# Last expert phase of a macaron layer: both token halves in 39 shared blocks, inputs fetched block by block

### What does this kernel compute?

```python
x = x + 0.5 * ffn(layernorm(x), router_w, w1, w2)     # x: 4 x 512 tokens of 128 values, f32
x = x + attn(layernorm(x), Qw, Kw, Vw)                # causal, one head
x = x + 0.5 * ffn(layernorm(x), router_w, w1, w2)

def ffn(x, router_w, w1, w2):                         # 8 experts, 128 -> 512 -> 128
    probs = softmax(x @ router_w.T)
    topv, topi = top_k(probs, 2)
    topv = topv / (topv.sum(-1) + 1e-9)
    cw = (one_hot(topi, 8) * topv[..., None]).sum(1)
    h = gelu(einsum("td,edh->teh", x, w1))
    y = einsum("teh,ehd->ted", h, w2)
    return einsum("te,ted->td", cw, y)
```

### What was edited?

The last phase takes the form of the first: `BLOCKS` falls from (39, 46) to (39, 39), and 9 blocks of the first half (`sure_end`) are run before the others. The normalised rows are stored to DRAM as they lie (`xn_rows2`, one plain DMA for each half), the one-hot matmuls write two tables (the token of each row of a block, and the number of the pick, 1 or 2), and POOL fetches each block by one indirect DMA. A row of a block that no pick owns gets a row of its own ahead of the others in `final_rows`. The scatters of normalised rows, the filling of their table, the second copies and the packed loads go. POOL also normalises the last half (DVE did), and issues the later 30 fetches in turns with the final stores of the pack four earlier. Both loads of final rows come after all blocks. PE takes no new pack's first product until the second half's table is there (`waits_for_rows`).

```diff
-BLOCKS = (SHARED_BLOCKS, GROUPS * MAX_BLOCKS)
-PHASE_STARTS = (0, SHARED_BLOCKS, sum(BLOCKS))
+PHASE_STARTS = (0, SHARED_BLOCKS, 2 * SHARED_BLOCKS)
-APART_PACKS = [1, 2] + [PACK] * 10 + [2, 1]
+LAST_PHASE_PACKS = [1, 2, 3, 3] + [1, 2, 3, 4, 4] + [4, 4, 3, 2, 2, 1]
+SURE_PACKS, FIRST_DONE_PACKS = (5, 4), (12, 9)
+        THIRD_ROWS_BESIDE = 4
+        THIRD_PIECES = (0, 1, 2, 5, 6)
+        RETURNS_BEHIND = 4
...
@@ sync
+            def store_rows(r):
+                g = r % GROUPS
+                sp.wait_ge(xn_ready, r * GT)
+                sp.dma_start(xn_rows2[g * GT * P:(g + 1) * GT * P, :].rearrange("(p t) d -> p t d", p=P), xn[g][:]
+                             ).then_inc(xn_stored[r], 16)
...
-            sp.wait_ge(scattered[0], 16 * TOP * GT)
-            load(PACKS)
-            load(PACKS + 1)
-            for n in range(PACKS + 2, ALL_PACKS):
-                if n == LAST_PACKS:
-                    sp.wait_ge(scattered[1], 16 * TOP * GT)
-                if n == THIRD_LOADED_BEFORE:
-                    sp.wait_ge(third_returned, 16 * MAX_BLOCKS)
-                    load_final(0)
-                load(n)
+            store_rows(2)
+            store_rows(3)
...
+            sp.wait_ge(returned[0], 16 * MAX_BLOCKS)
+            load_final(0)
             for t in range(0, GT, 2):
                 store_out(t)
+            sp.wait_ge(returned[1], 16 * (SHARED_BLOCKS - MAX_BLOCKS))
             load_final(1)
@@ gpsimd
             def gather_in(n):
+                m = 0 if n < PACKS else 1
+                if n == m * PACKS:
+                    pool.wait_ge(xn_stored[GROUPS * m], 16)
+                    pool.wait_ge(rows_known, 3 * m + 1)
+                if n == PACKS:
+                    pool.wait_ge(xT_ready, PACKS)
+                if n == sure_end(m):
+                    pool.wait_ge(xn_stored[GROUPS * m + 1], 16)
+                    pool.wait_ge(rows_known, 3 * m + 3)
+                tokens = (xn_rows, xn_rows2)[m][0:(GT if n < sure_end(m) else TILES) * P, :]
                 for c in blocks_of(n):
+                    b = c - PHASE_STARTS[m]
                     pool.indirect_dma_start(
+                        xb[:, b, :], None, tokens,
+                        bass.IndirectOffsetOnAxis(ap=row_in[m][:, b:b + 1], axis=0)).then_inc(x_fetched[n], 16)
...
-            scatter(2)
-            for n in range(PACKS, PACKS + RETURNED_AHEAD):
+            for n in range(PACKS, sure_end(1)):
+                gather_in(n)
+            normalise_rows(3)
+            for n in range(PACKS, sure_end(1) - 1):
                 store_final(n)
-            scatter(3)
-            for n in range(PACKS + RETURNED_AHEAD, ALL_PACKS):
+            for n in range(sure_end(1), ALL_PACKS):
+                gather_in(n)
+                if n - RETURNS_BEHIND >= sure_end(1) - 1:
+                    store_final(n - RETURNS_BEHIND)
+            for n in range(ALL_PACKS - RETURNS_BEHIND, ALL_PACKS):
                 store_final(n)
@@ vector
+            def route_third():
+                yield from pick(2)
+                yield from scale_shifted(2)
+                yield from place_first(2)
+                yield from slots_of_picks(2)
+                yield from experts_of(PHASE_STARTS[1], SURE_BLOCKS, seg_end[:, 0:E], 2)
+                yield True
+                yield from one_hot(2)
+                dve.wait_ge(rows_written, 3)
+                yield from following(v.tensor_copy(row_so_far[:].rearrange("p c n -> p (c n)"), row_ps[:, 0:2 * MAX_BLOCKS]))
+                v.tensor_copy(row_in[1][:, 0:SURE_BLOCKS], row_so_far[:, 0, 0:SURE_BLOCKS]).then_inc(rows_known, 1)
+                yield True
+                yield from final_rows_of(row_so_far[:, 0, 0:SURE_BLOCKS], row_so_far[:, 1, 0:SURE_BLOCKS], 0, SURE_BLOCKS)
+                yield from leave_for_second()
+                yield True
...
-            attend(1, lambda u: None)
+            attend(1, lambda u: next_part(third_route) if u in THIRD_PIECES else None)
...
             def beside_last(s):
-                if s < MAX_BLOCKS:
+                if s == 0:
+                    rest(rstd_of(GT, GT))
+                elif 2 <= s < SURE_BLOCKS + 2:
                     next_part(pieces)
-                if s in LAST_COMBINES:
-                    combine(2, pair_of(LAST_COMBINES.index(s)))
+                elif s > 1:
+                    next_part(late_gates)
...
+            expert_phase(1, beside_last, rows_ended)
+            for g in range(GROUPS):
+                for q in range(GT // 2):
+                    combine(GROUPS + g, pair_of(q))
@@ tensor
+                    waits_for_rows = m and n == sure_end(m) - 1
...
+                    if waits_for_rows:
+                        for j in range(len(blocks_of(n))):
+                            second_product(n, j)
+                        rows(3)
+                        turn(n + 1)
```

More of the change, by code:

```diff
@@ L83, in macaron @@
         slots_out = nc.dram_tensor("slots_out", (SHARED_BLOCKS * P, D), F32).ap()
+        xn_rows2 = nc.dram_tensor("xn_rows2", (TILES * P, D), F32).ap()
+        UNOWNED = SHARED_BLOCKS * P
         ROWS = TOP * GT * P
-        final_rows = nc.dram_tensor("final_rows", (GROUPS * ROWS + MAX_BLOCKS * P, D), F32).ap()
-        WIDE = D + 1
-        slots_in = [nc.dram_tensor(f"slots_in{g}", (MAX_BLOCKS * P, WIDE), F32).ap() for g in range(GROUPS)]
+        final_rows = nc.dram_tensor("final_rows", (UNOWNED + GROUPS * ROWS, D), F32).ap()
         w1_sb, w2_sb = sb("w1_sb", [P, E * H]), sb("w2_sb", [P, E * H])
@@ L150, in macaron @@
         in_block = sb("in_block", [P, TOP * GT, LATER_BLOCKS])
-        block_rows16 = sb("block_rows16", [P, TOP * GT, LATER_BLOCKS], F16)
+        block_rows16 = sb("block_rows16", [P, TOP * GT, 2, LATER_BLOCKS], F16)
         at_row16 = sb("at_row16", [P, TOP * GT, P], F16)
-        row_in, row_so_far = sb("row_in", [P, SHARED_BLOCKS], I32), sb("row_so_far", [P, MAX_BLOCKS])
-        past = sb("past", [1, MAX_BLOCKS, E - 1])
+        row_in = [sb(f"row_in{m}", [P, SHARED_BLOCKS], I32) for m in range(2)]
+        row_so_far = sb("row_so_far", [P, 2, MAX_BLOCKS])
+        row_known_f, code_known_f = sb("row_known_f", [P, LATER_BLOCKS]), sb("code_known_f", [P, LATER_BLOCKS])
+        final_f, final_row = sb("final_f", [P, LATER_BLOCKS]), sb("final_row", [P, SHARED_BLOCKS], I32)
+        past = sb("past", [1, SURE_BLOCKS, E - 1])
         past_seg = sb("past_seg", [1, LATER_BLOCKS, SEGMENTS - 1])
         expert_f, seg_no = sb("expert_f", [1, LATER_BLOCKS]), sb("seg_no", [1, LATER_BLOCKS], I32)
[L157 to L163, removed]
+        expert_at = sb("expert_at", [1, PHASE_STARTS[2]], I32)
+        xb = sb("xb", [P, SHARED_BLOCKS, D])
+        y_last = sb("y_last", [P, SHARED_BLOCKS, D])
         xT_pack = [sb(f"xT_pack{k}", [P, PACK * P]) for k in range(2)]
@@ L207, in macaron @@
         xn_ready = sem("xn_ready")
-        xn_stored = [sem(f"xn_stored{g}") for g in range(GROUPS)]
+        xn_stored = [sem(f"xn_stored{r}") for r in range(2 * GROUPS)]
         one_hots, rows_written, rows_known = sem("one_hots"), sem("rows_written"), sem("rows_known")
@@ L216, in macaron @@
         slotted, routed = sem("slotted"), sem("routed")
[L217 to L220, removed]
+        finals_known = sem("finals_known")
+        returned = [sem(f"returned{g}") for g in range(GROUPS)]
         final_loaded = [[sem(f"final_loaded{g}_{q}") for q in range(GT // 2)] for g in range(GROUPS)]
-        scattered = [sem(f"scattered{g}") for g in range(GROUPS)]
         gathered = [[sem(f"gathered{g}_{t}") for t in range(GT)] for g in range(GROUPS)]
-        x_fetched = [sem(f"x_fetched{n}") for n in range(PACKS)]
-        x_loaded = [sem(f"x_loaded{k}") for k in range(PACK_BUFS)]
+        x_fetched = [sem(f"x_fetched{n}") for n in range(ALL_PACKS)]
         y_stored = [sem(f"y_stored{k}") for k in range(PACK_BUFS)]
@@ L300, in pack_of, with sure_end @@
             return max(n for n in range(ALL_PACKS) if PACK_STARTS[n] <= c)
-        def group_of_pack(n):
-            return 0 if n < LAST_PACKS else 1
         def rows_of_pack(n):
[L308 to L313, removed]
+            return slice(PACK_STARTS[n] * P, (PACK_STARTS[n] + len(blocks_of(n))) * P)
+        def sure_end(m):
+            return m * PACKS + SURE_PACKS[m]
         def packs_until(n, first):
@@ L361, in _ @@
             sp.wait_ge(second_rows, GT)
-            sp.dma_start(xn_rows[GT * P:TILES * P, :].rearrange("(p t) d -> p t d", p=P), xn[1]
+            sp.dma_start(xn_rows[GT * P:TILES * P, :].rearrange("(p t) d -> p t d", p=P), xn[1][:]
                          ).then_inc(xn_stored[1], 16)
[L365 to L372, removed]
             def store(n):
@@ L378, in store @@
                 sp.dma_start(there, yb_pack[k][:, 0:size, :]).then_inc(y_stored[k], 16)
[L380 to L389, removed]
             def load_final(g):
```

(150 more changed lines are left out.)

192 lines of the change are left out of this document (57 added, 135 removed).

### Where does the old version spend its time?

How to read it: one execution, slowest core, us unless ns; L and a number is a source line. 1 busy time by engine, 2 the same in 40 slices (tenths; PEclk the granted TensorE clock), 3 DMA queues, 4 the chain that set the end, 5 groups by cost and what they waited for, 6 DMA issues and landing times.

```text
span 302.3 us, 5865 instructions
## 1 busy us (share of the span) xinstructions
PE 238.1 (79%) x1926; PEld 221.6 (73%) x1926; DVE 139.4 (46%) x560; ACT 136.7 (45%) x264; POOL 160.3 (53%) x192
## 2 busy tenths in 40 slices
PE   7648899999999958966478607899986999999600
PEld 7547799899899946565265507899975999999600
DVE  5698663315123684799457634451101111342405
ACT  3136528795467214621225507465660555563200
POOL 5355637777437737732607750127777665555730
PEclk9999999999999997995579957999996899999955
DMA  7983213233993321110001114111116124321124
GB/s 215 346 232 95 61 37 99 79 86 93 200 296 87 89 82 54 53 35 0 2 0 45 52 52 125 44 47 54 53 55 192 44 81 138 118 72 54 52 85 158
DMA packets 30556, 28.43 MB, mean 94 GB/s; under 512 B 3560, under 2 KB 25072, under 8 KB 30528
## 3 DMA queue, kind: packets, MB, share of 16 engines
q1 hardware_dynamic: 24704, 17.75, 19.3%
q0 software_dynamic: 4768, 9.79, 11.9%
q10 hardware_dynamic: 1056, 0.53, 0.6%
HBM read 15.23 MB, written 12.82 MB: 93 GB/s over the span
## 4 chain that ended last, share of the span: by engine, by line
PE 48%; DVE 18%; POOL 13%; issue 10%; DMA 8%; ACT 1%; POOLq 1%; DVEq 0%; SPq 0%; ACTq 0%
PE bank L1276 18%; PE bank L1262 17%; POOL slots_in L502 9%; DVE xs L1038 3%; PE bank L1250 2%; POOL y_rows L513 2%; DMA slots_out<-yb_pack 2%; PE bank L1316 2%; PE bank L1212 2%; PE bank L1319 2%; DMA y_rows<-final_rows 1%; DMA y_rows<-slots_out,slot_of 1%; DVE xT_pack L990 1%; POOL final_rows L526 1%; DVE stats L726 1%
## 5 line engine op out<-in xcount | busy, mean ns | idle before, releaser
L1262 PE MATMUL bank<-xT_pack,w_block 128*128 128x128 f32 x680 | 92.3, 281 | 4.9 <-DVE xT_pack L990 4.9
L1276 PE MATMUL bank<-w_sb,act 128*128 x680 | 90.2, 279 | 1.4 <-issue 0.9
L1262 PEld LDWEIGHTS bank<-xT_pack,w_block 128*128 128x128 f32 x680 | 84.6, 196 | 6.6 <-DVE xT_pack L990 6.6
L1276 PEld LDWEIGHTS bank<-w_sb,act 128*128 128x128 f32 x680 | 83.5, 195 | 2.0 <-issue 2.0
L591 ACT ACTIVATE act<-bank 128x512 f32<-128x512 f32 x85 | 50.8, 598 | 66.1 <-PE bank L1262 65.9
L585 ACT COPY w_block<-w_sb 128x512 f32 x85 | 51.7, 614 | 13.8 <-issue 13.8
L491 POOL DMA_INDIRECT xb_first<-xn_rows,row_in x39 | 37.2, 954 | 23.4 <-issue 11.3
L990 DVE COPY xT_pack<-bank 128x512 f32<-128x512 f32 (+3 forms) x32 | 16.3, 511 | 55.9 <-PE bank L1250 49.6
L513 POOL DMA_INDIRECT y_rows<-slots_out,slot_of x32 | 30.5, 954 | 21.3 <-DMA slots_out<-yb_pack 12.2
L502 POOL DMA_INDIRECT slots_in<-xn_numbered,slot_of x32 | 30.9, 965 | 19.8 <-DVE slot_of L831 10.4
L526 POOL DMA_INDIRECT final_rows<-xb_first,row_of x23 | 22.1, 961 | 30.9 <-DVE xb_first L1010 24.3
(11 more groups left out here) (172 smaller groups left out, 269.7 us busy)
## 6 DMA issues: line engine op xcount, KB each, us to landing
w_sb<-in_L_ffn_w SPq DMA_DIRECT2D x8, 512.0 KB, 8.0
xb_pack<-slots_in SPq DMA_DIRECT2D x10, 258.0 KB, 3.7
slots_in<-numbered SPq DMA_DIRECT2D x6, 387.0 KB, 6.3
y_rows<-final_rows SPq DMA_DIRECT2D x8, 256.0 KB, 4.0
xs<-in_L_attn_x SPq DMA_DIRECT2D x4, 256.0 KB, 3.6
out<-xs SPq DMA_DIRECT2D x8, 128.0 KB, 1.9
slots_out<-yb_pack SPq DMA_DIRECT2D x7, 128.0 KB, 2.8
slots_out<-yb_pack SPq DMA_DIRECT2D x4, 192.0 KB, 2.1
```

The costliest lines, as they stand in the source:

```text
L1262: mm = nc.tensor.matmul(h_of(c)[:, q * P:(q + 1) * P], w1_block[c % WIDE_BUFS][:, q * P:(q + 1) * P], xT_pack[n % 2][:, j * P:(j + 1) * P] ...
L1276: mm = nc.tensor.matmul(y_ps[n % 2][:, j * D:(j + 1) * D], act[c % WIDE_BUFS][:, q * P:(q + 1) * P], w2_sb[:, bass.ds(at + q * D, D)], sta ...
```

### What were the times without the change?

| what | value |
|---|---|
| time, median of 3 runs | 304.22 us (301.97 to 304.7) |
| span of the profiled execution, first to last instruction | 302.3 us |
| the profiled execution's granted TensorE clock, mean | 0.914 |
| busy: PE, POOL | 238.1 us (79%), 160.3 us (53%) |
| busy: DVE, ACT | 139.4 us (46%), 136.7 us (45%) |
| share of the chain that ended last: PE, DVE, POOL | 48%, 18%, 13% |
| moved by DMA | 28.43 MB, mean 94 GB/s |

### What was expected?

POOL was to bound the last phase: table at 202 us plus 79 us of indirect DMAs, last store near 281.5 us, then 2.2, 4.0 and 5.5 us, a span of about 293.5 us; predicted 295 us, range 287 to 305 us.

### Did it help?

Faster: a run takes 2.8% less time than it did.

The kernel after takes 295.38 us (median of 6 runs, 293.02 to 296.0), the kernel before 303.53 us (median of 6, 301.97 to 304.7). The ratio is 0.972, with a 95% interval of 0.9675 to 0.9765: about 8 us less. The execution that was profiled is the fastest of the six, 293.02 us, with a span of 291.3 us.

A forecast was written before the change was run, and what follows sets the result against it.

The forecast's parts named there:

- PE sets the pace of the last phase before, POOL's row of indirect DMAs after: Last phase: PE limits before, 1.89 us a block; after, POOL's 79 us of fetches and stores exceed PE's 57 us.
- 30 fetches and 33 final stores, 63 indirect DMAs of 1.25 us each, take 79 us: POOL in the last phase, from the second half's table on: 63 x 1.25 = 79 us still to issue.
- First product near 180 us, the second half's table at 202 us, last store issued at 281.5 us: Times expected in the kernel after: last phase's first product, table after nine blocks at 1.89 us, POOL's last store.
- The total: Whole kernel: span about 293.5 us against 302.3 us, 9 us less; predicted time 295 us, 0.75 chance of over 1% faster.
- The copy at 186.1 us: Last phase before: taken as the first block's copy, the point from which PE's 1.89 us a block was counted.
- the 1.89 us for a block: PE in the last phase before: 0.89 us for each product and 0.11 us for the transpose of a block.
- 5 us of the table's vector work in the attention: Second attention: the table's extra vector work, an estimated 5 us, now lies there.
- PE needs only 57 us for the 30 later blocks, against POOL's 79 us: Last phase behind the second half's table: PE needs 30 x 1.89 = 57 us, POOL 79 us, so POOL limits.
- The other side: Last phase at half PE speed: nine blocks 34 us, not 17, table at 219 us, about 312 us; slower chance 0.12.

### Why the prediction came out right, and where its sum was off

The forecast was 295 us, by an earlier start of the last phase and a new limit on POOL that takes back much of PE's saving; measured were 295.38 us against 303.53 us, ratio 0.972 (0.9675 to 0.9765).

The main cause of the measured 8.2 us, the larger of two parts, is the earlier start. From the second attention's first matmul to the phase's first product the two kernels' traces have 34.9 us before and 29.5 us after, 5.4 us less, because blocks fetched by a table don't wait for 16 scatters and a packed load: from the attention's end to that product it is 10.8 us before and 1.8 us after, while the attention itself became 3.7 us longer. Over all traces with the same code up to there it is 33.6 and 34.9 us against 29.5 to 31.2 us, 4.1 us by the means. With that start delayed by six extra fetches, 7.6 us of POOL, and all else kept, the kernel took 304.4 us, as long as before (ratio 1.0031, 0.9995 to 1.0067); that gives back more than the start had gained, so it shows that the start carries through to the end, not that it is the whole gain. The phase itself, first product to the landing of the last final store, became only 3.3 us shorter although PE has seven blocks, 13.2 us, less: POOL's 63 indirect DMAs behind the second half's table fill 80.7 us without a gap.

Step by step:

- *PE sets the pace of the last phase before, POOL's row of indirect DMAs after.* Right. With three of four matmuls left out in 8 late blocks, 10.7 us of PE's work, the kernel after took 296.62 us, no less than its 295.38 us; with the same left out the kernel before took 294.56 us, 8.7 us less by the medians. With 8 of POOL's later fetches left out the kernel after took 286.68 us, 9.4 us less by the ratios to the kernel before. The Trainium skill, page "Perfetto Trace Analysis", section "What "DMA-bound" means", lists such a case: the issuing engine's track is solid DMA slices, and these are the making of descriptors, not the moving of data. The trace agrees with its pattern: POOL's slices of about 0.96 us stand 0.30 us apart for 80.7 us, while the 16 DMA engines are busy only 0.19 of 200 to 225 us and 0.29 of 225 to 262 us.
- *30 fetches and 33 final stores, 63 indirect DMAs of 1.25 us each, take 79 us.* Measured 80.7 us, 1.28 us for each; one late store took 2.04 us instead of 0.96 us.
- *First product near 180 us, the second half's table at 202 us, last store issued at 281.5 us.* Measured 175.6, 197 and 279.2 us. The 180 us weren't added up from anything. The table's last column is written at 197.05 us, but the first fetch with it starts at 199.5 us, because three final stores stand ahead of it in POOL's order: a wait that the forecast lacked. From the first product to POOL's first fetch with the table it is 24.0 us where the forecast had 22 us.
- *The total.* That it came out so close is partly luck. The forecast's figures imply a start 3.2 us earlier (183.2 to 180 us) and a phase 5.5 us shorter (109.2 to 103.7 us), so the fewer blocks would have been the larger part; the two traces have 5.4 us, counted from the attention, and 3.3 us. In these two traces the two misses of 2.2 us cancel. The forecast's additions are loose as well, by less than 1 us: 202 + 79 is 281.0, not 281.5, and 281.5 + 2.2 + 4.0 + 5.5 is 293.2, not 293.5. The copy at 186.1 us, which it took for the first block's, is that of the second pack (the first block's starts at 182.61 us); the 1.89 us for a block don't depend on it.
- *5 us of the table's vector work in the attention.* The attention became 3.7 us longer in the two traces, 27.7 instead of 24.1 us; with the other traces of the same code it is 3.7 to 5.3 us.
- *PE needs only 57 us for the 30 later blocks, against POOL's 79 us.* This term was mis-sized, and a slack of 22 us that it implies doesn't exist. From its first product behind the table to its last one PE took 68.7 us: two waits for fetches, 2.99 and 1.60 us, and products of up to 2.08 us (1.06 us later) behind the 5.99 us wait for the table's first fetch. With 8 fetches left out, where PE waits for none of the later ones, it took 62.0 us. PE can't run ahead of its fetches either: they stand in turns with the stores, the last one at 262.96 us, and three of the last packs' results lie ready only 3.7 to 3.9 us before POOL stores them. With both products of 7 late blocks done twice, 12.5 us more for PE, the kernel took 301.25 us, 4.8 us more by the ratios; 22 us of slack would have absorbed all of it.
- *The other side, a late table because PE enters the phase at the low clock and nine blocks take 34 us.* It didn't happen in the traced execution: the granted clock was 1.00 from 174 to 200 us. PE stands still for 2.2 us ahead of the phase now, 10.2 us before. A little of it shows in the trace with three of four matmuls left out in 8 late blocks, whose code up to there is the same: the clock was 0.93 from 178 to 204 us, the phase's first product took 1.91 us instead of 1.06 us, and the later fetches began 28.8 us behind the phase's first fetch instead of 27.9 us.

What stays open: why the second attention's first matmul comes up to 3.4 us later in one trace than in another of the same code, how far the 3.3 us of the phase, read from one trace of either kernel, vary, and how much of the 1.8 us by which the delayed start cost more than its six fetches is more than noise.

### What carries over to other kernels?

Count instructions, not bytes, on an engine that issues indirect DMAs: the last phase has as many of them (78) as before, although all DMAs together moved 23.37 MB instead of 28.43 MB, and the order in which they must come, behind a late table, made them the limit as soon as PE had less to do. When work is taken from a limiting engine, add up the next engine's row from the event that it has to wait for, and compare the two lengths with their waits, not with their busy times: here 80.7 and 68.7 us, not 79 and 57. Then look at how long a result lies ready before the limiting engine takes it: here 3.7 us, and that, not the difference of the lengths, says how soon the other engine binds again. What moves the event ahead of a full row moves the end with it (a start 7.6 us later cost 9.4 us); what shortens another engine's work beside it doesn't (10.7 us less gave nothing).

### What did the runs show of the hardware that was not expected?

One of the last final stores is long in every run with this phase: 2.04 us in the kernel after at 275.63, against 0.96 us for the stores around it. DVE's rows of that time (the combines that add the first half's final rows to x), in the kernel after and in the kernel with 8 fetches fewer:

```profile
272.54 4.30 DVE L989 SCALAR_TENSOR_TENSOR xs<-y_rows,gate,xs 128x128 f32<-128x128 f32 x16
```

```profile
267.90 4.28 DVE L992 SCALAR_TENSOR_TENSOR xs<-y_rows,gate,xs 128x128 f32<-128x128 f32 x16
```

DVE's last combine ends at 276.84 and the long store at 277.67, 0.83 us later; with 8 fetches fewer the combines end at 272.18 and the store (at 270.17, 2.85 us) at 273.02, 0.84 us later. With three of four matmuls left out in 8 late blocks it is 0.83 us too (2.85 us long), with the products of 7 late blocks done twice 0.83 us (3.11 us long), and with the delayed start 0.84 us (2.58 us long). The stores issued earlier under the same combines, as at 273.11 and 274.37 in the kernel after, took 0.96 us. So one store lasts until the combines are over, and costs 1.1 to 2.2 us on the path that sets the end; that the combines hold it is inferred from these times, and why that one and not the others was not tried. The Trainium skill, page "SBUF — State Buffer", section "Who interferes with whom", says that a DVE instruction with two SBUF inputs contends with a GpSimd instruction that reads SBUF. The combines have two such inputs; the long store would fit that, the two of 0.96 us don't. No trace here shows whether a store reads SBUF while POOL issues it, so this is a possible reason and no more.
